# One run of 160 attention steps with double-buffered keys and values, and the maximum taken from PSUM

**Profiler page.** One profiled execution on the slowest core, in us unless ns is written; L12 is line 12 of the kernel. 1 busy time (PEld: TensorE's weight loads), 2 busy tenths in 40 slices (PEclk: granted clock), 3 DMA queues, 4 the chain that ended last, 5 costly groups with the idle time before them and its releaser, 6 DMA issues.

```text
span 691.0 us, 14939 instructions
## 1 busy us (share of the span) xinstructions
PE 570.1 (83%) x4067; PEld 513.6 (74%) x4068; DVE 499.1 (72%) x1473; ACT 425.8 (62%) x876; POOL 285.4 (41%) x433
## 2 busy tenths in 40 slices
PE   3994988988878998988798998878898997548894
PEld 2982588988855888988478888864898897447783
DVE  0518788889747898876678898847888897455662
ACT  3113688777547788864587788537877786224551
POOL 3103044565411654565025654540455654523333
PEclk9557999999999999999999999999999999768998
DMA  9639990000000000000000000000000000021000
GB/s 254 142 106 291 274 201 1 2 5 5 2 8 1 5 1 3 7 4 7 2 1 6 4 1 6 5 8 1 2 5 4 5 2 5 8 75 45 20 24 9
DMA packets 35189, 26.96 MB, mean 39 GB/s; under 512 B 2389, under 2 KB 31807, under 8 KB 34972
## 3 DMA queue, kind: packets, MB, share of 16 engines
q1 hardware_dynamic: 30620, 21.58, 12.8%
q0 software_dynamic: 1792, 3.02, 1.4%
q10 hardware_dynamic: 2688, 1.32, 0.9%
HBM read 12.90 MB, written 13.74 MB: 39 GB/s over the span
## 4 chain that ended last, share of the span: by engine, by line
issue 31%; PE 24%; DVE 17%; POOL 14%; ACT 4%; DMA 3%; DVEq 2%; SPq 2%; POOLq 1%; ACTq 0%
POOL pn L603 7%; PE O L1160 7%; PE PT L1150 4%; PE SL L1133 3%; DVE zero_mark L849 3%; DMA h_row<-in_txt_dram 2%; POOL stat L555 2%; PE SL L1179 2%; PE SL L1225 2%; DVE score L856 2%; PE O L1235 2%; PE SL L1169 2%; PE Q L1120 2%; POOL spread L552 1%; DVE QS L822 1%
## 5 line engine op out<-in xcount | busy, mean ns | idle before, releaser
L603 POOL TENSOR_SCALAR pn<-prob,rden 128x577 f32<-128x577 f32 x160 | 129.2, 808 | 261.2 <-DVE rden L840 235.8
L1160 PE MATMUL O<-V,pT 128*128 128x128 f32 (+1 forms) x1600 | 210.4, 279 | 7.4 <-DVE y_row L723 7.4
L1160 PEld LDWEIGHTS O<-V,pT 128*128 128x128 f32 (+1 forms) x1600 | 195.4, 195 | 11.6 <-issue 10.8
L856 DVE CUSTOM_DVE_ANT_0 score<-score,zero_mark 128x577 f32<-128x577 f32 x160 | 134.3, 839 | 12.3 <-DVE zero_mark L849 9.3
L419 ACT ACTIVATE prob<-score,rmax 128x577 f32<-128x577 f32 x160 | 123.9, 774 | 20.3 <-DVE rmax L856 19.2
L1150 PE MATMUL PT<-ident,pn 128*128 128x128 f32 (+1 forms) x800 | 118.7, 280 | 17.6 <-POOL pn L603 17.6
L412 ACT ACTIVATE score<-SL 128x577 f32<-128x577 f32 x160 | 104.5, 653 | 19.1 <-PE SL L1133 5.9
L1150 PEld LDWEIGHTS PT<-ident,pn 128*128 128x128 f32 (+1 forms) x800 | 92.9, 144 | 23.3 <-POOL pn L603 22.8
L1133 PE MATMUL SL<-KHL,QS 128*128 128x290 f32 x320 | 105.3, 343 | 4.4 <-ACT score L412 1.7
L426 ACT ACTIVATE pT<-PT 128x640 f32<-128x640 f32 x80 | 56.2, 703 | 67.4 <-PE PT L1150 65.9
L849 DVE TENSOR_SCALAR zero_mark<-score 128x577 f32<-128x577 f32 x160 | 91.5, 572 | 6.2 <-ACT score L412 4.7
(11 more groups left out here) (169 smaller groups left out, 817.7 us busy)
## 6 DMA issues: line engine op xcount, KB each, us to landing
rows_by_expert<-blank SPq DMA_DIRECT2D x8, 1254.0 KB, 13.9
stage<-in_x_dram SPq DMA_DIRECT2D x12, 196.0 KB
stage<-in_L_ffn_W_dram SPq DMA_DIRECT2D x1, 2048.0 KB, 8.8
stage<-in_L_tok_W_dram SPq DMA_DIRECT2D x1, 1176.0 KB, 5.8
V<-rows_by_expert SPq DMA_DIRECT2D x17, 66.0 KB, 1.8
h_row<-in_txt_dram ACTq DMA_DIRECT2D x4, 256.0 KB, 13.8
V<-in_L_attn_Wv_dram SPq DMA_DIRECT2D x1, 512.0 KB, 7.1
V<-in_L_attn_Wo_dram SPq DMA_DIRECT2D x1, 512.0 KB, 12.8
```

The costliest lines, as they stand in the source:

```text
L603: nc.gpsimd.tensor_scalar(pn[:, g % 2, 0:S], prob[:, g % 2, :], rden[:, g % 2:g % 2 + 1], 1.0, ALU.mult, ALU.mult).then_inc(p_normed, 1)
L856: nc.vector.tensor_tensor_reduce(score[:, g % 2, :], score[:, g % 2, :], zero_mark[:, :], -(K ** -0.5), 3e38, ALU.add, ALU.min, rmax[:, g ...
L1160: last = nc.tensor.matmul(O[:, 0:D], pT[0:n, g % 2, t * P:(t + 1) * P], Vt[0:n, t, h * D:(h + 1) * D], start=(h == 0 and t == 0), stop=(h ...
```

**Old kernel.**

| what | before |
|---|---|
| median time | 690.31 us |
| the profiled execution, its span | 691.0 us |
| TensorE busy (PE) | 570.1 us, 83% |
| VectorE busy (DVE) | 499.1 us, 72% |
| ScalarE busy (ACT) | 425.8 us, 62% |
| GpSimd busy (POOL) | 285.4 us, 41% |
| granted TensorE clock, 225 to 330 us | 0.98 of full speed |

**Reference program.**

```python
q = (x @ Wq).reshape(b, s, h, K); k = (x @ Wk).reshape(b, s, h, K); v = (x @ Wv).reshape(b, s, h, D)
scores = jnp.einsum('bqhk,bshk->hbqs', q, k) / np.sqrt(K)
scores = jnp.where(scores == 0, -1e9, scores)
o = jnp.einsum('hbqs,bshd->bqhd', jax.nn.softmax(scores, axis=-1), v).reshape(b, s, h * D) @ Wo + bo
h = x_in + layernorm(o + x) * gamma + beta          # x = layernorm(x_in)
# then: logits = layernorm(h) @ Ws + bs; each token goes to the expert of its largest probability
```

**Change tried.** The hardware loop over batches becomes one unrolled run of 160 steps. Keys and values have two buffers each (one set of values lies in the staging area, whose expert weights are now loaded in the last batch). Everything that is not a step (queries, the next batch's keys in halves, its values in halves, transposes and matmuls of the routing) becomes a piece with a fixed place in the steps and passes through one PSUM bank, `Q`, in a fixed order. VectorE marks zeros and takes the maximum straight from PSUM, and ScalarE makes all copies of the transposed probabilities. The low and high parts of the queries are crossed by two DMAs of GpSimd's queue instead of copies. The side work of a tile runs two rows later than its attention instead of one, and the DRAM buffer's blanks are written in 16 pieces during the first steps.

```diff
+    aux = [("q", 0), ("v", 0, 2 * NX)]
+    V_STEPS = [(0, 5)] + [(j, h) for j in range(1, NX) for h in (1, 5)] + [(NX, 1), (NX, 3), (NX, 5)]
+    for m in range(STEPS):
+        row, h = divmod(m, H)
+        b, j = divmod(row, NT)
+        now = []
...
+        if h == 0 and row + 1 < TILES:
+            now.append(("q", row + 1))
+        if h == 2 and row >= 2:
+            now.append(("turn", row - 2))
+        if h == 4 and row >= 2:
+            now.append(("route", row - 2))
+        if h == 7 and row >= 2:
+            now.append(("rank", row - 2))
+        if b + 1 < B and j < NX and h in (3, 6):
+            now.append(("k", b + 1, j, h // 6))
+        if b + 1 < B and (j, h) in V_STEPS:
+            now.append(("v", b + 1, V_STEPS.index((j, h))))
+        AUX_AT[m] = now
+        aux += now
...
 # ScalarE
-                    nc.scalar.activation(score[:, g % 2, :], slots[slot][:, AT:AT + S], ACT.Copy).then_inc(free[slot], 1)
...
+            for m in range(STEPS + LAG):
+                for use in AUX_AT.get(m, ()):
+                    if use[0] == "q":
+                        queries_hi(use[1])
+                    if use[0] == "k":
+                        keys_hi(*use[1:])
+                    if use[0] == "v":
+                        values(*use[1:])
+                    if use[0] == "turn":
+                        keep_turned(use[1])
+                if m >= LAG:
+                    evacuate(m - LAG)
...
+                    exponentials(m)
 # GpSimd
+            def cross_queries(r):
...
+                pool.dma_start(QX[0:K, r % 2, :, :], QS[K:2 * K, r % 2, :, :]).then_inc(q_crossed, 16)
+                pool.dma_start(QX[K:2 * K, r % 2, :, :], QS[0:K, r % 2, :, :]).then_inc(q_crossed, 16)
 # VectorE
-                    nc.vector.tensor_scalar(zero_mark[:, :], score[:, g % 2, :], 0.0, -1e9 * K ** 0.5,
-                                            ALU.is_equal, ALU.mult).then_inc(z_done, 1)
...
-                    nc.vector.tensor_copy(pT[:, g % 2, :], PTf[:, 0:NT * P]).then_inc(pt_evac, 1)
...
+            def keys_lo(b, i, part):
...
+                    nc.vector.tensor_tensor(KHL[b % 2][K:2 * K, h, a:c], Q[par * K:par * K + K, 0:c - a],
+                                            KHL[b % 2][0:K, h, a:c].bitcast(F32), ALU.subtract)\
+                        .then_inc((k_lo, aux_taken)[par], 1)
...
+                nc.vector.tensor_scalar(zero_mark[:, :], slots[g % 2][:, AT:AT + S], 0.0, -1e9 * K ** 0.5,
+                                        ALU.is_equal, ALU.mult).then_inc(z_done, 1)
+            def mask_and_max(g):
+                dve.wait_ge(z_done, g + 1)
+                if g >= 2:
+                    dve.wait_ge(exp_done, g - 1)
...
+                nc.vector.tensor_tensor_reduce(score[:, g % 2, :], slots[g % 2][:, AT:AT + S], zero_mark[:, :],
+                                               -(K ** -0.5), 3e38, ALU.add, ALU.min,
+                                               rmax[:, g % 2:g % 2 + 1]).then_inc(max_done, 1)
...
+            for m in range(STEPS):
...
+                mark_zeros(m)
...
+                if m >= 1:
+                    reciprocals(m - 1)
+                mask_and_max(m)
...
+                for use in AUX_AT[m]:
+                    if use[0] == "q":
+                        queries_lo(use[1])
+                    if use[0] == "k":
+                        keys_lo(*use[1:])
...
 # TensorE
+            def aux_bank(*use):
+                if AUX[use] > 0:
+                    pe.wait_ge(aux_taken, AUX[use])
+                return Q
...
+            def scores(g):
+                r, h = divmod(g, H)
+                b, t = divmod(r, NT)
+                if g >= 2:
+                    pe.wait_ge(max_done, g - 1)
+                if h == 0:
+                    pe.wait_ge(q_crossed, 32 * (r + 1))
...
+                to = slots[g % 2]
...
+            for m in range(STEPS + LAG + 1):
+                now = AUX_AT.get(m, ())
+                for use in now:
+                    if m > 0 and use[0] == "q":
+                        queries(use[1])
+                    if use[0] == "k":
+                        keys(*use[1:])
+                if m < STEPS:
...
+                    scores(m)
...
+                for use in now:
+                    if use[0] == "v":
+                        new_values(*use[1:])
...
+                for use in now:
+                    if use[0] == "turn":
+                        turn_tile(use[1])
...
+                if LAG <= m < STEPS + LAG:
+                    turn(m - LAG)
+                for use in now:
+                    if use[0] == "route":
+                        route_tile(use[1])
+                    if use[0] == "rank":
+                        rank_tile(use[1])
+                if m > LAG:
+                    values(m - LAG - 1)
...
-LEAD, QSTEP = 3, 0
+LAG = 3
```

More of the change, by code:

```diff
@@ L53, in early_fusion_kernel @@
     assert D == P and NX * P == NTXT and SEQ <= P and H * K == 4 * P
[L58 to L68, removed]
+    PER_BATCH = NT * H
+    STEPS = B * PER_BATCH
+    NSLOTS = 3
+    aux = [("q", 0), ("v", 0, 2 * NX)]
+    V_STEPS = [(0, 5)] + [(j, h) for j in range(1, NX) for h in (1, 5)] + [(NX, 1), (NX, 3), (NX, 5)]
+    AUX_AT = {}
+    for m in range(STEPS):
+        row, h = divmod(m, H)
+        b, j = divmod(row, NT)
+        now = []
+        if m == 0:
+            now.append(("v", 0, 2 * NX + 1))
+        if h == 0 and row + 1 < TILES:
[12 more added lines that the diff above has]
+        aux += now
+    aux += [("b1",)]
+    for T in (TILES - 2, TILES - 1):
+        aux += [("turn", T), ("route", T), ("rank", T)]
+    AUX = {use: n for n, use in enumerate(aux)}
+    assert H // 2 == NX and len(AUX) == len(aux)
     with ExitStack() as ctx:
@@ L200, in early_fusion_kernel @@
         slots.append(PTf)
[L201 removed]
+        LG = P
         RK = LG + E
@@ new lines, in values, with first_values @@
+            def values(b, n):
+                act.wait_ge(aux_filled, AUX["v", b, n] + 1)
+                if b >= 2:
+                    act.wait_ge(pv_done, (b - 1) * PER_BATCH)
+                nc.scalar.activation(Vt[b % 2][:, n // 2, n % 2 * 512:n % 2 * 512 + 512], Q[:, :], ACT.Copy)\
+                    .then_inc(aux_taken, 1)
+            def first_values(t, slot):
+                act.wait_ge(first_filled, H // 2 + t + 1)
+                nc.scalar.activation(Vt[0][:, t, :], slots[slot], ACT.Copy).then_inc(first_values_act, 1)
@@ L378, in sum_logits, with keep_turned @@
+            def keep_turned(T):
+                act.wait_ge(aux_filled, AUX["turn", T] + 1)
+                nc.scalar.activation(x3T[:, :], Q[:, 0:P], ACT.Copy).then_inc(aux_taken, 1)
+            def sum_logits(T):
+                act.wait_ge(aux_taken, AUX["route", T] + 1)
+                act.wait_ge(pbest_done, T)
                 nc.scalar.activation(lg_exp[:, :], neg_lg[:, :], ACT.Exp, bias=neg_max[:, 0:1], scale=-1.0,
                                      accum_out=lg_den[:, 0:1]).then_inc(lg_summed, 1)
[L381 to L411, removed]
-                    nc.scalar.activation(score[:, g % 2, :], slots[slot][:, AT:AT + S], ACT.Copy).then_inc(free[slot], 1)
[L414 to L429, removed]
-                    act.wait_ge(filled, at_fill + (n + 1))
-                    nc.scalar.activation(Vt[:, t, :], slots[slot], ACT.Copy).then_inc(free[slot], 1)
-                values(0)
-                copy_scores(0)
-                copy_scores(1)
-                exponentials(0)
-                values(2)
-                copy_scores(2)
-                exponentials(1)
-                values(4)
-                for g in range(STEPS):
-                    if g >= 2:
-                        exponentials(g)
-                    if 1 <= g < STEPS - 2:
-                        copy_scores(g + 2)
-                    if g % 2 == 1:
-                        evacuate(g - 1)
-                    if g % H in QSTEPS_ACT and g // H + 1 < NT:
-                        queries(g // H + 1, QSTEPS_ACT.index(g % H))
-                    if g % H == 3:
-                        sum_logits(at_tile + g // H)
-                    if g == STEPS - 4:
-                        act.wait_ge(pre_evac, 8 + B)
-                        act.wait_ge(q_lo, (at_tile + NT) * 2 + 1)
-                        nc.scalar.activation(xs[:, :], xT_all[:, bass.ds(b, 1), :].rearrange("p a n -> p (a n)"),
-                                             ACT.Copy).then_inc(xs_ready, 1)
@@ new lines, in evacuate @@
+            def evacuate(g):
+                act.wait_ge(p_turned, g + 1)
+                if g >= 2:
+                    act.wait_ge(pv_done, g - 1)
+                nc.scalar.activation(pT[:, g % 2, :], PTf[:, 0:NT * P], ACT.Copy).then_inc(pt_evac, 1)
+            first_keys_hi(0)
+            first_keys_hi(1)
+            queries_hi(0)
+            first_keys_hi(2)
+            first_keys_hi(3)
+            first_values(0, 1)
+            values(0, 2 * NX)
```

(197 more changed lines are left out.)

627 lines of the change are left out of this document (242 added, 385 removed).

**After the run.** Change in run time: -5.8%.

| | before | after |
|---|---|---|
| median time | 690.12 us (4 runs) | 650.17 us (4 runs) |
| ratio | | 0.942, 95% interval 0.938 to 0.947 |
| span of the profiled execution | 691.0 us | 648.5 us |
| first scores start | 75.75 us | 75.81 us |
| first scores of one batch to those of the next, three times | 133.5, 133.3, 133.3 us | 121.2, 122.2, 122.1 us |

The change saves 40 us by the medians and 42.5 us between the two profiled executions. Where an execution of a kernel came out some per cent slower than the others of it, only the fast ones are compared. The table places the 42.5 us: the three boundaries give back 84.1 - 11.1 = 73.0 us, the last batch 9.0 us; the other steps of the first three batches get 38.5 us longer, and the tail 1.0 us. (A batch's first row differs from the later ones: 19.0 us before and 24.1 us after.)

What follows compares the result with a forecast made beforehand. TensorE was taken as the limit: from 59.5 us, batches of 3 x 109.5 + 101 = 430 us, about 16 for the first fill and 10 for extra values and drain end the loop near 515; with the tail, 613 us, range 588 to 652.

Steps and rivals of the forecast that it cites:

- the empty refill between batches: At the batch boundary: some 23 us of a 132.4 us batch were refill; the next batch's keys and values now fill steps.
- The first term: In each row of eight steps: 1.3 us of waits, for the single auxiliary bank and GpSimd's side work.
- The second term: Inside the batch's steps: TensorE's making of the next batch's keys and values adds about 8.5 us a batch.
- the forecast's 109.5: Time in us of each of the first three batches: 5 x 18.9 + 8.5 = 103, plus 1.3 of waits a row.
- The maximum from PSUM as a relief of VectorE and ScalarE: In the steps: score copy gone, zero mark 0.74 us from PSUM, both engines under 18 us a row, TensorE stays the limit.
- The start, the drain and the tail: Outside steady batches: loop from 59.5 us, first fill about 16 us, extra first values and drain about 10, tail 2 longer.
- The way to a slower time: At the one auxiliary PSUM bank: some 137 passes holding TensorE 0.9 us each beyond 489 us give about 710; slower 0.05.

**Why the prediction was right about the direction and too high on the gain.**

- **The main cause.** The change gained because the empty refill between batches went away: the interval between two steps across a boundary fell from 28.0 to 3.7 us, three times, 73.0 us in all, as the next batch's keys and values were made in pieces between steps. With all pieces made at once at the boundary, the changed kernel took 750.2 us in one run, 100 us more than with the pieces spread, and 60 us more than before. The prediction put its gain there, and that held.
- **Where the rest went.** Of those 73.0 us, 38.5 were given back inside the batches, whose rows grew from 21.7 to 24.9 us. That is about the size of the moved work itself, some 40 us for three batches; the waits in a row stayed at about 3 us and only changed their holder: before, 37 us of TensorE's recorded waits were put down to GpSimd's products, and after the change most are for the bank. The forecast of 613 us, a saving of 77, had rows of about 21.9 us in mind, with 8.5 us of moved work a batch and with the waits of a row falling from 2.8 to 1.3 us. These two terms of the sum were mis-sized.
- **The first term: the waits, 1.3 us a row.** TensorE waited about 3.0 us a row: 24.9 us less eight gapless steps (17.6 us), queries (0.92), two value pieces (0.96 each), two key pieces (0.49 each) and some 0.5 us of routing matmuls. The largest holder was the single auxiliary bank. A piece stays in it until every engine that reads it has taken its share, and VectorE took its own only after the maximum of the step. When VectorE took the pieces before the maximum, and made the third normalisation earlier too, the kernel took 623.9 us, 26.2 us less; the queries' hold of the bank fell by 0.86 us and the interval behind them by 0.85 us. TensorE's recorded waits for the bank fell by 15.9 us and those for the normalisation by 5.0, so the bank is the larger part. Some 1.2 us of waits a row are left, not traced further.
- **The second term: 8.5 us for the next batch's keys and values.** It came to about 13.5 us: a value piece takes 0.96 us of TensorE (275.03 to 275.99 in its timeline), ten of them 9.6 us; a key piece makes the two steps around it 0.36 and 0.13 us longer, eight of them 3.9 us. That is 5 us a batch. The prediction does not show how it came to 8.5. The kernel makes a value piece in one matmul, which the timeline counts as two records (x2); each record taken for a piece would give some 4.6 us for the values and 8.5 in all, which would explain it. With 108 us of work a batch, the measured 122 us leave 14 us of waits; the forecast's 109.5 had 103 and 6.5.
- **The maximum from PSUM as a relief of VectorE and ScalarE.** The size was nearly right: the zero mark took 758 ns, 740 were estimated, and ScalarE was busy 16.6 of 25.0 us, VectorE 18.7 (under 18 was forecast). The role was not. It was counted as a relief beside the path; the runs show it as a condition of the gain. With the copy put back on ScalarE the changed kernel took 691.3 us, no better than before; with half of the transposed copies moved back to VectorE as well, it was about 2.5% slower than before in two runs. The kernel before, with the maximum from PSUM alone, took 846.8 us. In the copied form the copy stood on ScalarE in front of the exponential and the transposed copies: TensorE's recorded waits for the transposed copies grew from 1.8 to 23.4 us, and, as the maximum came later too, the queries held the bank 0.65 us longer. How the 41 us divide between these is not shown. In the old order the slot, now freed only by the maximum, set TensorE and VectorE to wait for each other. Whether the copy would still be dear with the takes before the maximum was not tried.
- **The start, the drain and the tail** came out as forecast: first scores at 75.8 us, the tail 1.0 us longer.
- **The way to a slower time** named the right place at twice its price: 137 passes through one bank at 0.9 us would have made 710 us. The waits were some 14 us in each of three batches and 2.5 us in three rows of the last, 50 us, 0.37 us a pass, and not all of them were for the bank.

On the bank itself, the Trainium skill's page "PSUM — Partial Sum Buffer", in the section "PSUM bank collisions raise a hardware error", says that two engines must not touch one bank in the same partitions at once, even at different columns, and that software has to order them. By that rule a piece of eight columns fills a bank as surely as one of 512, and the free columns beside another buffer would be no second lane. No run here shows it: all these pieces overlap in columns anyway.

**What to carry to other kernels.**

Work moved out of a boundary into a steady loop is not free there: the gaps of the loop may stay, as here, beside it. Price the buffer it passes through by the time from its fill to its last take, add these times over one period and compare the sum with the period (here 21.0 of 24.9 us). An engine that empties a shared bank should do it before its own long work of the step, when that work has slack: this order, with one normalisation made earlier, was worth 26 us. And test the parts of a combined change apart: here one part alone cost 157 us, and the other without it gained nothing.

**What the runs showed of the hardware.**

GpSimd's multiplication shows from where VectorE's maximum reads. The page's lines of the changed kernel, and below them those of the changed kernel with the copy of the scores put back:

```profile
L644 POOL TENSOR_SCALAR pn<-prob,rden 128x577 f32<-128x577 f32 x160 | 120.1, 751 | 251.1 <-DVE rden L877 186.1
```

```profile
L654 POOL TENSOR_SCALAR pn<-prob,rden 128x577 f32<-128x577 f32 x160 | 178.5, 1115 | 229.2 <-DVE rden L887 202.7
...
L894 DVE TENSOR_SCALAR zero_mark<-score 128x577 f32<-128x577 f32 x160 | 74.8, 468 | 150.5 <-ACT score L456 149.8
```

With the copy, the zero mark reads SBUF and takes 468 ns instead of 758, and GpSimd's instruction, the same in both, 1115 ns on average instead of 751. It is not the zero mark that slows it: in the kernel before, where both read such a copy too, the 96 multiplications that the timeline lists singly beside a zero mark and no maximum take 0.75 us, and the 40 beside a maximum 0.94 us on average. In the timeline with the copy, two of VectorE's maxima, which now read scores and marks both from SBUF, stand so to two multiplications of GpSimd:

```profile
264.75 0.76 DVE L903 CUSTOM_DVE_ANT_0 score<-score,zero_mark 128x577 f32<-128x577 f32 x1
264.94 1.19 POOL L654 TENSOR_SCALAR pn<-prob,rden 128x577 f32<-128x577 f32 x1 [2.70 <-DVE rden L887]
...
267.87 0.76 DVE L903 CUSTOM_DVE_ANT_0 score<-score,zero_mark 128x577 f32<-128x577 f32 x1
268.89 0.75 POOL L654 TENSOR_SCALAR pn<-prob,rden 128x577 f32<-128x577 f32 x1 [1.59 <-PE PT L1221]
```

The 141 multiplications that run beside a maximum take 0.87 to 1.28 us, 1.16 on average; the 19 others take 0.75. In the changed kernel, whose maximum reads the scores from PSUM, all take 0.74 to 0.78 us, though 152 of them run beside a maximum. The Trainium skill's page "SBUF — State Buffer", section "Who interferes with whom", says that a VectorE instruction with two SBUF inputs contends with a GpSimd instruction that reads SBUF; the trace agrees, with 0.41 us for each meeting.

The other way round, VectorE waits for GpSimd: in the changed kernel the third normalisation (`x<-h_row,stat`) takes 0.77 us in the ten rows in which it starts 0.05 to 0.07 us behind GpSimd's multiplication, 0.52 us in one row and 0.34 or 0.35 us in the nine others. With VectorE's takes and this normalisation put earlier it meets no multiplication and takes 0.34 or 0.35 us every time.

The granted clock was 1.00 while steps followed each other, and 0.50, the lower of TensorE's two levels (1.2 GHz), in 46 us of one boundary (341 to 387 us) of the changed kernel with all pieces of a batch made there at once; TensorE spent most of them on single pieces with waits of 0.7 to 1.5 us between them. A value piece was busy 2.07 us there and 1.05 to 1.13 us between steps. A bubble in TensorE's work was thus paid twice.
